# Weighing gathered expert rows on ScalarE and adding them on VectorE in a Macaron block

### Which function is being tuned?

```python
def ffn(x):                                   # E = 31 experts, top 3
    shared = gelu(x @ ws1 + bs1) @ ws2 + bs2
    vals, idx = top_k(softmax(x @ Wr + br), 3)
    routed = sum over the 3 chosen e of vals[e] * (gelu(x @ We1[e] + Be1[e]) @ We2[e] + Be2[e])
    return shared + routed + x

def attn(x):                                  # 16 heads of 8, causal, 4 sequences of 1024
    q, k, v = split(x @ qkv_w.T + qkv_b); q = relu(q) + 1e-6; k = relu(k) + 1e-6
    num = q . cumsum(k outer v); den = max(q . cumsum(k), 1e-6)
    return (num / den) @ out_w.T + out_b

x = x + 0.5 * ffn(layernorm(x))
x = x + attn(layernorm(x))
x = x + 0.5 * ffn(layernorm(x))
```

### Which lines change?

ScalarE gets a function `weigh` that multiplies gathered rows in place by their half gates, one 128x128 activation for each tile and choice, twelve for a quad. VectorE waits for a whole quad (`quad_weighed`) and adds each of its three choices with one 128x512 operation, for all quads; gpsimd adds none. ScalarE weighs quads 0 and 1 of group 0 in experts(1), two activations in each of 12 chunks; quads 2 and 3 of each group in its tile loop; quad 0 of group 1 at tiles 9 and 10 of group 0's loop, and quad 1 of group 1 after that loop. `link` and the two-step fill at the start of route(2), which runs the first stages of quad 1 of group 1, are unchanged. The moves of gpsimd start at tile 3 in place of 5.

```diff
--- before.py
+++ after.py
@@ -230,7 +230,7 @@
         ys_stored = [sem(f"ys_stored{r}") for r in range(RING)]
         y_gathered = [sem(f"y_gathered{r}") for r in range(2)]
         norm_ready = sem("norm_ready")
-        choice_added = sem("choice_added")
+        quad_weighed = sem("quad_weighed")
         xa_ready = sem("xa_ready")
         group_norm_ready = sem("group_norm_ready")
         xa_transposed = sem("xa_transposed")
@@ -338,9 +338,7 @@
             return bank[7 if q != 1 and t >= EARLY else 6]
 
         MOVES = 2
-        MOVES_FROM = 5
-
-        POOL_ADDS = {at + k: (j, k) for at, j in ((0, 2), (4, 3)) for k in range(TOPK)}
+        MOVES_FROM = 3
 
         block = ctx.enter_context(nc.Block())
 
@@ -490,20 +488,6 @@
                                    v_aug[:, n % 2, :, :].unsqueeze(3).broadcast_to([P, HEADS, HA, HD]), ALU.mult
                                    ).then_inc(kv_ready, 1)
 
-            def add_choice(g, j, k):
-
-                n = g * QUADS + j
-                done = len(POOL_ADDS) * g + list(POOL_ADDS.values()).index((j, k))
-                if k == 0:
-                    pool.wait_ge(y_gathered[n % 2], 16 * 4 * TOPK * (n // 2 + 1))
-                    pool.wait_ge(shared_out_read, QUADS * GROUPS)
-                if done > 0:
-                    pool.wait_ge(choice_added, done)
-                a = g * GT + 4 * j
-                y = y_tok[:, a:a + 4, k, :]
-                link(pool.tensor_tensor(y, y, half_gate[:, a:a + 4, k:k + 1].broadcast_to([P, 4, D]), ALU.mult))
-                pool.tensor_tensor(x[:, a:a + 4, :], x[:, a:a + 4, :], y, ALU.add).then_inc(choice_added, 1)
-
             ROWS = GT * TOPK
             for move, q in ((scatter, 0), (scatter, 1), (gather, 0)):
                 for row in range(ROWS):
@@ -513,8 +497,6 @@
             for g, move, q in ((0, gather, 1), (1, scatter, GROUPS)):
                 for t in range(GT):
                     outer(g * GT + t)
-                    if t in POOL_ADDS:
-                        add_choice(g, *POOL_ADDS[t])
                     if t >= MOVES_FROM:
                         for row in range(MOVES * (t - MOVES_FROM), MOVES * (t - MOVES_FROM + 1)):
                             move(q, row)
@@ -540,6 +522,19 @@
                     ins = act.activation(xa[:, i, :], x[:, g * GT + 4 * j + i, :], ACT.Identity,
                                          bias=shift4[:, i:i + 1], scale=rstd4[:, i:i + 1])
                 ins.then_inc(xa_ready, 1)
+
+            def weigh(g, j, lo, hi):
+
+                n = g * QUADS + j
+                if lo == 0:
+                    act.wait_ge(y_gathered[n % 2], 16 * 4 * TOPK * (n // 2 + 1))
+                    act.wait_ge(slots_ready, len(SLOT_PARTS) * (g + 1))
+                for i in range(lo, hi):
+                    t, k = g * GT + 4 * j + i // TOPK, i % TOPK
+                    ins = act.activation(y_tok[:, t, k, :], y_tok[:, t, k, :], ACT.Copy,
+                                         scale=half_gate[:, t, k:k + 1])
+                if hi == 4 * TOPK:
+                    ins.then_inc(quad_weighed, 1)
 
             def turned(g, j):
 
@@ -653,6 +648,10 @@
                         store(C - 1, i)
                         results(C, i)
                         store(C, i)
+                    k = C - q * CHUNKS - (CHUNKS - 4 * RING)
+                    if q == 1 and 0 <= k < 4 * TOPK:
+                        lo = 2 * (k % (2 * TOPK))
+                        weigh(0, k // (2 * TOPK), lo, lo + 2)
 
                 chunk_steps(act, q, step)
 
@@ -701,8 +700,16 @@
                     if t % 4 == 0 and t + 4 < GT:
                         normed(g, t // 4 + 1)
                     attended(t)
+                    if t < 2:
+                        weigh(g, 2, 2 * TOPK * t, 2 * TOPK * (t + 1))
+                    elif 3 <= t < 6:
+                        weigh(g, 3, 4 * (t - 3), 4 * (t - 2))
+                    elif g == 0 and 9 <= t < 11:
+                        weigh(1, 0, 2 * TOPK * (t - 9), 2 * TOPK * (t - 8))
                     early_rows(t - GT + 2 * EARLY_QUADS)
                 early_rows(2 * EARLY_QUADS + 1)
+                if g == 0:
+                    weigh(1, 1, 0, 4 * TOPK)
 
             for q in range(GROUPS):
                 route(q)
@@ -1269,14 +1276,9 @@
                     if not tail:
                         weights(C + 1, i)
                         turned(C + 1, i)
-                    k = c - (CHUNKS - 4 * RING)
-                    if q == 1 and 0 <= k < 2 * TOPK:
-                        if k % 2 == 0 and k:
-                            dve.wait_ge(dve_step, quad_step[0])
-                        quad_step[0] = mark(add_choice(0, 0, k // 2, (2 * (k % 2), 2 * (k % 2) + 1)))
-                    elif q == 1 and k >= 2 * TOPK:
-                        k -= 2 * TOPK
-                        for k in (TOPK,) if k == 0 else range(TOPK - 1 + 2 * k, TOPK + 1 + 2 * k):
+                    k = c - (CHUNKS - 4 * RING) - 2 * TOPK
+                    if q == 1 and k >= 0:
+                        for k in (2 * k, 2 * k + 1):
                             if k < QUAD_STAGES:
                                 quad_stage(0, 0, k)
 
@@ -1303,16 +1305,17 @@
             def quad_stage(g, j, k):
 
                 n = g * QUADS + j
-                if k == TOPK and (j, 0) in POOL_ADDS.values():
-                    dve.wait_ge(choice_added, len(POOL_ADDS) * g + list(POOL_ADDS.values()).index((j, k - 1)) + 1)
-                elif k > 0:
+                if k > 0:
                     dve.wait_ge(dve_step, quad_step[0])
+                else:
+                    dve.wait_ge(quad_weighed, n + 1)
                 if k == TOPK and n >= 1:
                     dve.wait_ge(norm_ready, n)
                 if k == QUAD_STAGES - 2 and n >= 1:
                     dve.wait_ge(xa_ready, n)
                 if k < TOPK:
-                    ins = add_choice(g, j, k)
+                    a = g * GT + 4 * j
+                    ins = dve.tensor_tensor(x[:, a:a + 4, :], x[:, a:a + 4, :], y_tok[:, a:a + 4, k, :], ALU.add)
                 else:
                     ins = norm_stage(k - TOPK, g * GT + 4 * j, 0, 4, quad_norm, (rstd4[:], shift4[:]))
                 if k < QUAD_STAGES - 1:
@@ -1353,9 +1356,9 @@
                         for i in range(QUADS_AHEAD, QUAD_STAGES):
                             quad_stage(g, 1, i)
                     for at, j in ((3, 2), (7, 3)):
-                        i = TOPK + 2 * (5 * (t - at) + k)
+                        i = 4 + 2 * (5 * (t - at) + k)
                         for i in range(i, min(i + 2, QUAD_STAGES)):
-                            if i >= TOPK:
+                            if i >= 0:
                                 quad_stage(g, j, i)
                     i = 5 * (t - GT + 4) + k
                     if g == 0 and 0 <= i < QUAD_STAGES:
```

### What does the profiler show before the change?

One profiled execution on the slowest core, in us unless ns is written; L12 is line 12 of the kernel. 1 busy time (PEld: TensorE's weight loads), 2 busy tenths in 40 slices (PEclk: granted clock), 3 DMA queues, 4 the chain that ended last, 5 costly groups with the idle time before them and its releaser, 6 DMA issues.

```text
span 692.6 us, 11415 instructions
## 1 busy us (share of the span) xinstructions
PE 488.1 (70%) x2877; PEld 382.2 (55%) x2877; DVE 494.4 (71%) x1598; ACT 246.8 (36%) x713; POOL 485.8 (70%) x465
## 2 busy tenths in 40 slices
PE   3938708993997869787767798896289849989100
PEld 3736608882986446454643454566189839977000
DVE  6893816772787598898989979997767627633952
ACT  3314004670665413222421332333056616653000
POOL 3077877777777776664778666687777777777774
PEclk9975867996998798886757978995589969999655
DMA  6998118975996000000120000001189759941332
GB/s 192 304 314 260 42 53 227 271 224 145 248 263 166 7 5 19 23 16 16 46 53 9 0 16 23 24 27 51 52 243 256 229 152 258 266 138 50 96 96 63
DMA packets 125871, 85.61 MB, mean 124 GB/s; under 512 B 10270, under 2 KB 117186, under 8 KB 125826
## 3 DMA queue, kind: packets, MB, share of 16 engines
q1 hardware_dynamic: 71938, 39.45, 19.7%
q0 software_dynamic: 12288, 25.19, 13.0%
q10 hardware_dynamic: 41600, 20.45, 10.5%
HBM read 39.70 MB, written 45.35 MB: 123 GB/s over the span
## 4 chain that ended last, share of the span: by engine, by line
PE 29%; DVE 27%; POOL 22%; issue 12%; DVEq 3%; DMA 3%; ACT 2%; POOLq 0%; ACTq 0%
POOL y_tok L478 13%; POOL xs_rows L465 8%; PE bank L906 6%; PE bank L928 5%; PE bank L893 4%; DVE num_den L1375 3%; DVE hot_slots L1370 3%; PE bank L886 3%; DVEq L1240 2%; PE bank L743 2%; DVE x L1290 2%; DVE xsT L1256 1%; PE bank L970 1%; PE bank L812 1%; DVE top_id L1147 1%
## 5 line engine op out<-in xcount | busy, mean ns | idle before, releaser
L465 POOL DMA_INDIRECT xs_rows<-xn,slots x192 | 193.3, 1007 | 85.4 <-issue 55.7
L478 POOL DMA_INDIRECT y_tok<-ys_rows,slots x192 | 189.1, 985 | 56.8 <-issue 55.6
L645 ACT ACTIVATE hT<-bank,w_ring 128x128 f32<-128x128 f32 x312 | 91.8, 365 | 130.0 <-PE bank L906 126.8
L1250 DVE COPY w_ring<-experts 128x257 f32 x312 | 87.6, 323 | 38.2 <-issue 22.5
L489 POOL TENSOR_TENSOR w_ring<-qk,v_aug 128x1152 f32<-128x1152 f32 x32 | 70.8, 2214 | 54.4 <-ACT qk L564 54.1
L906 PE MATMUL bank<-xsT,w_ring 128*128 128x128 f32 x624 | 93.4, 288 | 8.8 <-DVE xsT L1256 8.7
L1256 DVE COPY xsT<-bank 128x384 f32<-128x384 f32 x104 | 57.2, 550 | 54.8 <-PE bank L886 54.2
L886 PE MATMUL bank<-ident,xs_in 128*128 128x128 f32 x312 | 54.4, 289 | 51.4 <-DMA xs_in<-xs_rows 39.1
L906 PEld LDWEIGHTS bank<-xsT,w_ring 128*128 128x128 f32 x624 | 81.8, 200 | 14.9 <-DVE xsT L1256 14.6
L893 PE MATMUL bank<-w_ring,hT 128*128 128x128 f32 x624 | 87.2, 276 | 1.2 <-ACT hT L645 1.2
L928 PE MATMUL bank<-w_ring,tri 128*128 128x360 f32 (+1 forms) x192 | 81.9, 571 | 3.2 <-POOL w_ring L489 1.8
(11 more groups left out here) (157 smaller groups left out, 763.8 us busy)
## 6 DMA issues: line engine op xcount, KB each, us to landing
xs_in<-xs_rows SPq DMA_DIRECT2D x104, 192.0 KB
ys_rows<-ys_out ACTq DMA_DIRECT2D x104, 192.0 KB
xs_rows<-ys_out SPq DMA_DIRECT2D x2, 4992.0 KB, 26.3
xs_rows<-xn,slots POOLq DMA_INDIRECT x192
y_tok<-ys_rows,slots POOLq DMA_INDIRECT x192, 2.5
out_dram<-x SPq DMA_DIRECT2D x7, 256.0 KB, 2.4
x<-in_L_attn_x_dram SPq DMA_DIRECT2D x2, 512.0 KB, 4.4
out_dram<-x SPq DMA_DIRECT2D x4, 64.0 KB, 1.6
```

What stands on the lines that cost most here:

```text
L465: pool.indirect_dma_start(xs_rows[g], bass.IndirectOffsetOnAxis(slots[:, n, k:k + 1], 0), xn[:, n, :], None).then_inc(xs_scattered[g], 16)
L478: pool.indirect_dma_start(y_tok[:, g * GT + t, k, :], None, ys_rows[g], bass.IndirectOffsetOnAxis(slots[:, g * GT + t, k:k + 1], 0)).then_ ...
L645: ins = act.activation(hT[:, C % 2, u * P:(u + 1) * P], bank[2 + C % 2][:, u * P:(u + 1) * P], ACT.Gelu, bias=w_ring[:, C % RING, u, 2 * F ...
L1250: ins = dve.tensor_copy(w_ring[:, C % RING, u:u + 1, :], experts[:, bass.ds(e, 1), :])
```

### What were the times without the change?

| what | value |
|---|---|
| median of 3 runs | 695.97 us (690.63 to 699.05) |
| profiled execution, and its span | 694.37 us, 692.6 us |
| busy PE, DVE, ACT, POOL | 488.1, 494.4, 246.8, 485.8 us |
| chain that ended last, shares | PE 29%, DVE 27%, POOL 22%, issue 12% |
| attention of group 0, 226 to 328 us: DVE, PE, POOL, ACT busy | 87.91, 84.60, 66.06, 29.20 us |
| route(2), 328 to 374 us: DVE, POOL busy | 41.40, 37.53 us |
| attention of group 1, 374 to 466 us: DVE, PE, POOL, ACT busy | 84.19, 79.18, 63.18, 28.26 us |
| route(3), 466 to 503 us: DVE, POOL busy | 27.10, 28.46 us |

### Did it help?

The edit cost 0.59% of the run time.

The changed kernel takes 699.71 us (median of 20 runs, 693.01 to 704.28), the kernel before 694.44 us beside it (20 runs). The ratio on record is 1.0059, with a 95% interval of 1.0039 to 1.0079: 0.59% slower, 4.1 us of 694.44. The quotient of the two medians alone is a little larger, 1.0076 or 5.3 us; the text goes by the ratio. The profiled execution took 702.31 us, 2.6 us over its median, so its span of 700.6 us (692.6 before) shows about twice the difference that the many runs show.

A forecast was written before the change was run, and what follows sets the result against it. The prediction took gpsimd to set the end, the time following when scatter(3) can begin. Its terms, 3 + 9 + 8 - 5 - 6 - 3 + 3 - 1, gave 8 us slower, about 704 us, range 692 to 717 us.

The forecast's parts named there:

- the wait: Start of route(2): the fill waits for twelve weighings lasting 5 us after ScalarE's copy, so the statistics start 9 us later.
- uneven waits: A term of 3 us of loss added to the sum, with no place in the kernel given.
- 3 us of loss in experts(1): In experts(1), two more activations exceed ScalarE's 0.40 us of idle in a chunk, so 12 chunks grow by some 3 us.
- 1 us of gain for the sooner moves: Before scatter(3): moving four rows sooner alone is worth about 1 us.
- gpsimd sets the end: From 496.7 us gpsimd issues scatters and gathers with only 0.3 us between; the time follows when scatter(3) can begin.
- gpsimd and VectorE both hold scatter(3) back: gpsimd's last scatter(2) row ends at 497.6 us and VectorE has the first slots at 496.4 us, so both hold scatter(3).
- A weighing takes 0.41 us: In experts(1), a scaled activation on ScalarE takes 0.41 us; two more in a chunk are 0.8 us.
- VectorE's adds and waits in the loops: Tile loops: adds of quads 2 and 3, 2 us each, plus waits of 2 to 4 us; half returned, 8 us lost.
- the short operations that stood beside gpsimd's adds: Small VectorE operations that stood until a gpsimd add ended go, saving 3 us in each group, 6 us in the sum.
- Three wide adds for quad 0 of group 1: In attention, three wide VectorE adds take some 2.5 us where twelve tile operations took about 7.3 us, 5 us less.
- The 3.63 us cast: In route(2), the cast held by a late outer product and add should shrink by 3 us.

### Why was the prediction right in direction and twice too large?

The main cause: the change made VectorE wait at the start of route(2) for ScalarE to weigh the last of the quads, quad 1 of group 1. Before, VectorE added eight of that quad's twelve tile rows itself in that place, in the 2.48 us between the last output of the loop and the group's statistics. Now its first stages, which stand ahead of the statistics in program order, wait 8.77 us for twelve weighings that ScalarE begins after the loop. With these twelve moved into tiles 13 and 14 of the loop and nothing else altered, the wait is 0.70 us, route(2) falls from 45.64 to 39.44 us and the kernel takes 690.45 us, a ratio of 0.994 to the kernel before where the full change has 1.0059. So the place of these weighings costs 8.3 us (5.7 to 10.9 us by the intervals); everything else in the change together gains about 4 us (1.9 to 6.3), and the measured loss of 4.1 us is the difference.

The forecast was 8 us slower. It had the wait right, at 9 us. What failed is the rest of its sum, which it put at a gain of 1 us in all and which came to about 4 us. Three of its terms are the fault: 3 us of loss for uneven waits, put in without a row; 3 us of loss in experts(1), where about 1 us was measured; and 1 us of gain for the sooner moves, read off the wrong row, where the stretch they bear on became 3.0 us shorter. The tile loops missed the other way in the full change, and what they are worth stays open.

Point by point:

- *gpsimd sets the end, and the time follows the start of scatter(3).* The profile agrees: from the first row of scatter(3) to the last gather it is 183.89 us before and 184.94 us after. Scatter(3) began 6.9 us later in the profiled execution, which ended 8.0 us later.
- *gpsimd and VectorE both hold scatter(3) back, and moving four rows sooner alone is worth about 1 us.* Misread. The prediction took the row of gpsimd at 496.68 us for the last of scatter(2); by count the last is the one at 497.93 us, which ended at 499.34 us, and VectorE's slots had been there since 496.45 us. So gpsimd alone held scatter(3) back, for about 3 us. With the moves sooner the stretch from the last output to scatter(3) is 28.25 to 29.04 us in five kernels, against 31.52 us. That edit alone still gained nothing in all (ratio 1.0028, 0.9998 to 1.0057): gpsimd was done sooner and stood 3.38 us until VectorE had the slots.
- *The statistics of route(2) start near 348.4 us, 9 us later.* They started at 348.55 us, 9.4 us later. The step is right, and the run with the weighings in the loop shows that the wait is paid. That the time is met so closely is part luck: the twelve weighings took 3.60 us and not 5 us, and the loop had ended 1.45 us later.
- *A weighing takes 0.41 us, and 12 chunks of experts(1) grow by 3 us.* The growth was mis-sized. In experts(1) a pair of weighings took 0.69 to 0.82 us, as forecast, but the first attention output came 1.0 us later; over kernels with and without these weighings it varied between 234.8 and 238.2 us. After the loop, twelve in a row took 0.30 us each: 0.41 us was the pace of an activation with both a bias and a scale read from memory, and a weighing has only the scale. The Trainium skill, "ScalarE: Activation LUTs", section "What ACT_TABLE_LOAD costs", puts a further pointer operand at about 93 ns; the trace agrees roughly, since four activations with bias and scale took 1.65 us, 0.41 us each, and twelve with a scale 3.60 us, 0.30 us each.
- *VectorE's adds and waits in the loops cost 8 us in both groups; the short operations that stood beside gpsimd's adds give back 6 us.* Not settled. Together these predict 2 us. Tiles 0 to 8, where quads 2 and 3 are added, grew by 3.2 us in each group in the full change, and by 5.2 and 1.6 us with the last weighings in the loop, which alters nothing there. With these adds three gaps later in the loops the waits of 2.5 and 1.9 us were gone and group 1's loop took 94.29 us (94.27 us with the waits); with the adds back on gpsimd the tiles were only 1.7 us shorter in each group.
- *Three wide adds for quad 0 of group 1 save 5 us.* Too large: from tile 11 to 12 it is 11.83 us before and 9.80 us after, 2.0 us less, and 8.47 or 8.48 us in the three other kernels with the wide adds. A wide add beside an outer product took 2.66 us and another 1.96 us, where free ones take 0.68 us.
- *The 3.63 us cast shrinks by 3 us.* About right in its effect. The cast is 0.17 us, though another operation of route(2) took 2.11 us beside an outer product; from the statistics to the first output of group 1 it is 35.24 us against 37.92 us, 2.7 us less.
- *Plus 3 us for uneven waits.* This term rested on no row, and nothing in the runs answers to it: the waits of VectorE in the two loops, those for weighed quads left out, are 12.0 us before, 14.2 us in the full change and 9.0 us with the last weighings in the loop. Without it the sum is 5 us, close to the 4.1 us measured; that the other errors nearly cancel is luck.

The profiled execution of the changed kernel was 8.0 us longer than that of the kernel before, just the forecast, and that is chance too: it lay 2.6 us over its median, and its two loops were 3.7 us longer than before, where they were 1.5 us shorter with the last weighings moved.

Where the 4 us of gain lie is only partly settled. The sooner moves are one place, as told above, though 1.0 to 1.9 us of their 3 us come back behind the start of scatter(3), where the first row takes 2.12 us after a wait and 0.96 us without one. The largest difference from the kernel before goes with TensorE's granted clock. In tiles 8 to 15 of group 0, where quad 0 of group 1 is added:

| | before | after | last weighings in the loop |
|---|---|---|---|
| stretch | 48.51 us | 45.78 us | 39.68 us |
| granted clock of TensorE, mean share of its 2.4 GHz | 0.79 | 0.85 | 0.96 |
| TensorE busy | 40.6 us | 37.0 us | 33.3 us |

From tile 8 to 12 the last two kernels have the same code, and took 29.49 us at a clock of 0.92 and 25.36 us at 1.00. Whether the clock made the stretch short or a denser stretch kept the clock up, no run shows, as none held the clock fixed. The main cause does not rest on it: of the executions with a mean clock of 0.824, three of the full change took 696.6 to 698.1 us, two with the last weighings in the loop 690.0 and 690.8 us, and one of the kernel before 693.4 us.

### What carries over to other kernels?

When work moves from one engine to another, look for the point where the old owner had it done in a gap: the new owner's place in its own program order decides when it ends, and a filler that was free becomes a wait ahead of the critical work. Twelve operations of 0.30 us cost 8.3 us more after the loop than in its tiles 13 and 14, where VectorE's wait for them was 0.70 us. An engine with 24 us less to do gives no time back if it then waits for the same partner, as gpsimd did for ScalarE's features (54.1 us before, 82.4 us after) and for VectorE's slots (none before, 2.2 us after).

### What did the runs show of the hardware?

A VectorE operation with both inputs in SBUF stood until an outer product of gpsimd had ended, and a wide one did so as a short one did. So did short operations with one input: a 128x16 TENSOR_SCALAR took 2.14 us where most of its kind took 0.15 to 0.22 us, and a 128x6 cast took 3.63 us, through an outer product and the multiplication behind it, where it took 0.17 us in the changed kernel. The first add of quad 0 of group 1 and gpsimd at that time, in the changed kernel:

```profile
312.46 2.66 DVE L1318 TENSOR_TENSOR x<-x,y_tok 128x512 f32<-128x512 f32 x1
...
316.44 0.68 DVE L1318 TENSOR_TENSOR x<-x,y_tok 128x512 f32<-128x512 f32 x1
```

```profile
312.40 2.17 POOL L487 TENSOR_TENSOR w_ring<-qk,v_aug 128x1152 f32<-128x1152 f32 x1 [0.69 <-ACT qk L559]
```

The outer product ended at 314.57 us, and the add ended at 315.12 us, 0.55 us later, where a free one takes 0.68 us in all. The reduction behind each tile's sums, with one input too, did not stand: its mean was 1.35 us both before and after. The Trainium skill, "SBUF — State Buffer", section "Who interferes with whom", says that a VectorE instruction with two SBUF inputs contends with a gpsimd instruction that reads SBUF, and calls the port pair they share an exclusive lock; the 2.66 and 0.68 us agree. So fewer, wider operations did not escape these stands: each one that met an outer product paid its rest, and two of the three wide adds for quad 0 of group 1 did.
